# A graph layer's edge stage: edge features transposed by the host, and the edge bias added in PSUM ahead of the product with gathered rows

### What is the reference?

```python
h = jnp.maximum(_layernorm(x, axis=-1), 0.0)
node_t = h @ W_node + b_node
edge_t = edge_attr_128 @ W_edge + b_edge
messages = node_t[src] * edge_t
aggregated = jax.ops.segment_sum(messages, dst, num_segments=6250)
out = x + aggregated @ W_out + b_out
```

### What does the change do?

The host lays `edge_attr` out as groups of 1024 edges by 128 features, already transposed, and `src`, `dst` and `x` by tile. The turning of edges and of indices on TensorE goes, with ScalarE's copies. `ps_E` has four banks instead of two; VectorE adds the bias in place in the bank and then writes `msg` as bank times gathered rows, and the one-hot compares with a copy of the iota that lies in PSUM. The bias of the next pair is added ahead of a multiply. The clearing of `aggT` on GpSimd moves to the start of the kernel, the loads of `x` move from GpSimd's queue to SyncE's, and the node stage is written out in one flat loop. The gathers, 1612 of 128 rows, are issued as before.

```diff
-        e_sb = sb("e_sb", [P, 2, TPG * K])
-        eT_sb = sb("eT_sb", [P, 2, 4, P])
+        e_sb = sb("e_sb", [P, 2, GE])
...
-        ps_E = [ps(f"ps_E{i}", [P, 2, D]) for i in range(2)]
+        ps_E = [ps(f"ps_E{i}", [P, 2, D]) for i in range(4)]
         ps_A = [ps(f"ps_A{i}", [P, H, 256]) for i in range(2)]
-        ps_B = [ps(f"ps_B{i}", [P, BW]) for i in range(2)]
+        ps_B = ps("ps_B", [P, BW])
+        ps_I = ps("ps_I", [P, BW])
...
-                sp.wait_ge(e_turned, 2 * g - 2)
-                sp.dma_start(e_sb[:, s, :].rearrange("p (c n) -> p c n", c=2),
-                             edge_attr[bass.ds(g * GE, GE), :].rearrange("(c p j) k -> p c (j k)", c=2, j=4)
-                             ).then_inc(e_loaded[s], 16)
+                sp.wait_ge(edge_mm, 4 * g - 4)
+                sp.dma_start(e_sb[:, s, :].rearrange("k (a e) -> k a e", a=1),
+                             edge[bass.ds(g, 1), :, :].rearrange("a k e -> k a e")).then_inc(e_loaded[s], 16)
...
-            pool.wait_ge(idx_turned, 8)
-            pool.memset(aggT[:], 0.0).then_inc(consts_set, 1)
...
+            pool.memset(base_all[:, KQ:4 * IT], 0).then_inc(consts_set, 1)
+            pool.memset(aggT[:], 0.0).then_inc(agg_zero, 1)
...
+            nc.scalar.copy(ps_I[:, 0:WIN], iota_w[:, 0:WIN]).then_inc(iota_shown, 1)
...
                 nc.vector.tensor_tensor(sel[:, u % 2, :, :],
-                                        iota_w[:, 0:WIN].unsqueeze(1).to_broadcast([P, 4, WIN]),
-                                        rel[:, 4 * u:4 * u + 4, bass.ds(i, 1)].to_broadcast([P, 4, WIN]),
+                                        ps_I[:, 0:WIN].unsqueeze(1).to_broadcast([P, 4, WIN]),
+                                        rel[:, bass.ds(16 * i + 4 * u, 4)].unsqueeze(2).to_broadcast([P, 4, WIN]),
                                         ALU.is_equal).then_inc(sel_ready, 1)
...
-                nc.vector.tensor_tensor(msg[:, 2 * (u % 2) + r, :, :], ps_E[r][:], bias2[:, 1, :, :], ALU.add
+                nc.vector.tensor_tensor(ps_E[j % 4][0:TE], ps_E[j % 4][0:TE], bias2[0:TE, 1, :, :], ALU.add
                                         ).then_inc(edge_added, 1)
...
-                nc.vector.tensor_tensor(msg[:, q, :, :], msg[:, q, :, :], gathered[:, s, 2 * q:2 * q + 2, :], ALU.mult
+                nc.vector.tensor_tensor(msg[0:TE, q, :, :], ps_E[q][0:TE], gathered[0:TE, s, 2 * q:2 * q + 2, :], ALU.mult
                                         ).then_inc(msg_ready, 1)
...
                 for u in range(3 if last else 4):
-                    add_bias(i, u, 0)
                     one_hot(i, u)
+                    add_bias(i, 2 * u + 1)
                     multiply(i, u, 0)
-                    if not (isinstance(i, int) and i == FIRST and u == 0):
+                    if not (isinstance(i, int) and i == 0 and u == 0):
                         flush(*((i, u - 1) if u else (i - 1, 3)))
-                    add_bias(i, u, 1)
-                    if u % 2 == 1 and not last:
-                        stage_indices(i, u // 2)
+                    if u < 3:
+                        if not (last and u == 2):
+                            add_bias(i, 2 * u + 2)
+                    else:
+                        add_bias(i + 1, 0)
                     multiply(i, u, 1)
+                    if u % 2 == 1 and not last:
+                        stage_indices(i, u // 2)
...
-                    last = nc.tensor.transpose(ps_T[u % 2][:, t, :], e_sb[:, s, j * K:(j + 1) * K], ident[:])
-                last.then_inc(e_turned, 1)
...
+                if not (isinstance(i, int) and i == 0 and j < 4):
+                    pe.wait_ge(msg_ready, m - 3)
                 for t in range(2):
-                    last = nc.tensor.matmul(ps_E[r][:, t, :], eT_sb[:, u % 2, 2 * r + t, :], we_sb[:],
+                    c = 2 * (j % 4) + t
+                    last = nc.tensor.matmul(ps_E[j % 4][0:TE, t, :], e_sb[:, (j // 4) % 2, c * TE:(c + 1) * TE], we_sb[:],
                                             start=True, stop=True)
                 last.then_inc(edge_mm, 1)
...
+                for j in range(8):
+                    edge_product(i, j + 2)
+                    sum_pair(i, j)
...
+    edge = edge.reshape(tiles // TPG, TPG * TE, k).transpose(0, 2, 1)
```

More of the change, by code:

```diff
@@ L23, with gnn_program @@
 import numpy as np
-def gnn_program(nc, x, src, dst, edge_attr, w_node, b_node, w_edge, b_edge, w_out, b_out, out):
+TE = 128
+TPG = 8
+QUAD = 4 * TE
+def gnn_program(nc, x, src, dst, base, edge, w_node, b_node, w_edge, b_edge, w_out, b_out, out):
     import concourse.bass as bass
@@ L36, in gnn_program @@
     P = 128
-    N, D = x.shape
-    E, K = edge_attr.shape
+    N, D = out.shape
+    G, K, GE = edge.shape
     H = D // P
     EPS = 1e-5
[L41 to L47, removed]
+    NTILE = src.shape[1]
+    KQ = base.shape[1]
     WIN = 80
-    IE = 2 * GE
+    IT = -(-KQ // 4)
+    PAIRS = 2 * KQ
     NT = -(-N // P)
@@ L152, in gnn_program @@
         flag_ready = sem("flag_ready")
-        x_loaded = [sem(f"x_loaded{z}") for z in range(2)]
+        iota_shown = sem("iota_shown")
+        x_loaded = [sem(f"x_loaded{c}") for c in range(NQ)]
         stats_done = sem("stats_done")
@@ L225, in _, with load_x @@
         def _(sp):
+            def load_x(c):
+                t, n = chunk(c)
+                sp.dma_start(xt(t, n), x[:, t * D:(t + n) * D]).then_inc(x_loaded[c], 16)
+            load_x(0)
             sp.dma_start(wn_sb[:], w_node.rearrange("(h p) d -> p h d", p=P)).then_inc(wn_loaded, 16)
[L228 to L234, removed]
+            for t in range(2):
+                sp.dma_start(bias2[:, 0, t, :], b_node.rearrange("(a d) -> a d", a=1).to_broadcast([P, D])
+                             ).then_inc(bias_loaded, 16)
+            for c in range(1, 4):
+                load_x(c)
+            sp.dma_start(dst_i[:], dst).then_inc(dst_loaded, 16)
+            sp.dma_start(base_all[:, 0:KQ], base.to_broadcast([P, KQ])).then_inc(base_loaded, 16)
+            for c in range(4, 8):
+                load_x(c)
+            sp.dma_start(src_all[:], src).then_inc(idx_loaded, 16)
+            for c in range(8, NQ):
+                load_x(c)
+            for k, b in ((1, b_edge), (2, b_out)):
                 for t in range(2):
@@ L240, in _ @@
             for s in range(2):
-                sp.dma_start(e_sb[:, s, :].rearrange("p (c n) -> p c n", c=2),
-                             edge_attr[s * GE:(s + 1) * GE, :].rearrange("(c p j) k -> p c (j k)", c=2, j=4)
-                             ).then_inc(e_loaded[s], 16)
-            def store_pair(i, u):
-                v = 4 * i + u
-                sp.wait_ge(node_copied, v + 1)
[L249 to L254, removed]
+                sp.dma_start(e_sb[:, s, :], edge[s]).then_inc(e_loaded[s], 16)
+            for v in range(NPAIR):
+                sp.wait_ge(node_copied, v + 1)
+                sp.dma_start(rows_of(node_table, 2 * v, 2), msg[:, v % 2, :, :]).then_inc(node_stored[v % 2], 16)
             sp.wait_ge(node_copied, NPAIR + 1)
@@ L280, in _ @@
             with sp.If(flag > 0):
[L281 to L295, removed]
+                with sp.Fori(0, G) as g:
+                    with sp.Fori(0, TPG) as j:
+                        sp.wait_ge(g_go, g * TPG + j + 1)
+                        sp.dma_start(e_sb[:, 0, 0:TE].rearrange("k (a e) -> k a e", a=1),
+                                     edge[bass.ds(g, 1), :, bass.ds(j * TE, TE)].rearrange("a k e -> k a e")
+                                     ).then_inc(g_loaded, 16)
             sp.wait_ge(last_ready, 1)
@@ L378, in _ @@
             gather(IT - 1, 0)
-            gather(IT - 1, 1, TT)
+            gather(IT - 1, 1, 4)
             pool.wait_ge(flag_ready, 1)
@@ L384, in _ @@
             with pool.If(flag > 0):
-                def gather_tile(tau):
-                    pool.wait_ge(g_loaded, 64 * (tau + 1))
+                with pool.Fori(0, NTILE) as tau:
+                    pool.wait_ge(g_go, tau + 1)
                     pool.sem_inc(g_turn, 1)
-                    pool.indirect_dma_start(out=gathered[:, 0, 0, :], out_offset=None, in_=node_table,
-                                            in_offset=bass.IndirectOffsetOnAxis(ap=s_idx[:, 0:1], axis=0)
+                    pool.indirect_dma_start(out=gathered[0:TE, 0, 0, :], out_offset=None, in_=node_table,
+                                            in_offset=bass.IndirectOffsetOnAxis(ap=s_idx[0:TE, 0:1], axis=0)
@@ L390, in gather_tile, with deviation @@
                                             ).then_inc(g_rows, 16)
-                with pool.Fori(0, -(-E // P)) as tau:
-                    gather_tile(tau)
         @block.scalar
         def _(act):
-            def deviation(i, z):
-                act.wait_ge(moments_done, 2 * i + z + 1)
-                nc.scalar.activation(std[:, z, :], mv[:, z, :, 1], ACT.Sqrt, bias=eps_col[:, 0:1]).then_inc(std_done, 1)
-            def normalise(i, u):
```

(227 more changed lines are left out.)

362 lines of the change are left out of this document (139 added, 223 removed).

### What does the profiler show before the change?

The page is one execution under the profiler, slowest core; times in us unless marked ns, Lnnn a source line. Parts: engine busy times, 40 slices in busy tenths (PEclk is TensorE's granted clock), DMA queues, the critical chain, the costliest instruction groups (busy, mean ns, idle before and its releaser), DMA issues.

```text
span 2244.4 us, 41460 instructions
## 1 busy us (share of the span) xinstructions
PE 1881.4 (84%) x11811; PEld 1556.8 (69%) x11811; DVE 1468.7 (65%) x2844; ACT 296.3 (13%) x523; POOL 1674.8 (75%) x1646
## 2 busy tenths in 40 slices
PE   5788888888888888888888888888888888888887
PEld 4676676766776776776776776766776776776776
DVE  5666666666666666666666666666666666666665
ACT  4411111111111111111111111111111111111110
POOL 4477777777777777777777777777777777777775
PEclk9899999999999999999999999999999999999998
DMA  7344544545445555555555555555555555555553
GB/s 221 107 147 146 153 150 150 154 152 152 151 155 151 151 156 150 152 154 151 151 156 152 151 155 151 150 154 152 152 154 152 152 155 151 151 153 154 152 153 97
DMA packets 149000, 339.51 MB, mean 151 GB/s; under 512 B 30158, under 2 KB 44068, under 8 KB 148782
## 3 DMA queue, kind: packets, MB, share of 16 engines
q0 software_dynamic: 79152, 217.79, 34.2%
q1 hardware_dynamic: 63574, 115.48, 15.5%
q10 hardware_dynamic: 6256, 6.03, 0.8%
HBM read 326.38 MB, written 12.80 MB: 151 GB/s over the span
## 4 chain that ended last, share of the span: by engine, by line
POOL 33%; issue 26%; DMA 23%; DVE 7%; DVEq 5%; PE 4%; POOLq 1%; ACT 0%; SPq 0%; ACTq 0%
POOL gathered L370 33%; DMA gathered<-node_table,src_stage 22%; DVE msg L636 4%; DVEq L651 4%; PE ps_E L809 1%; PE ps_E L878 1%; DMA aggT<-in_dst 1%; DVE src_stage L659 1%; PE ps_A L893 1%; DVE msg L646 1%; DVE aggT L654 1%; DVE src_stage L589 0%; DMA node_table<-msg 0%; DVEq L654 0%; DVEq L659 0%
## 5 line engine op out<-in xcount | busy, mean ns | idle before, releaser
L370 POOL DMA_INDIRECT gathered<-node_table,src_stage x1612 | 1633.1, 1013 | 507.1 <-issue 440.6
L893 PEld LDWEIGHTS ps_A<-sel,msg 128*128 128x128 f32 x6448 | 801.0, 194 | 567.8 <-DVE msg L646 544.8
L893 PE MATMUL ps_A<-sel,msg 128*128 128x80 f32 x6448 | 902.4, 284 | 307.3 <-DVE msg L646 307.1
L878 PE MATMUL ps_E<-we_sb,eT_sb 128*128 128x256 f32 x3224 | 861.4, 390 | 20.8 <-ACT eT_sb L471 20.7
L646 DVE TENSOR_TENSOR msg<-msg,gathered 128x512 f32<-128x512 f32 x806 | 558.9, 693 | 441.1 <-DMA gathered<-node_table,src_stage 433.5
L636 DVE TENSOR_TENSOR msg<-ps_E,bias 128x512 f32<-128x512 f32 x806 | 554.5, 688 | 172.1 <-PE ps_E L878 171.4
L878 PEld LDWEIGHTS ps_E<-we_sb,eT_sb 128*128 128x128 f32 x3224 | 559.8, 193 | 69.2 <-DVE msg L636 23.3
L471 ACT COPY eT_sb<-ps_T 128x512 f32<-128x512 f32 x403 | 235.6, 585 | 1721.2 <-PE ps_T L866 1721.2
L866 PE MATMUL ps_T<-ident,e_sb 128*128 128x128 f32 x1612 | 245.4, 275 | 0.0
L654 DVE TENSOR_TENSOR aggT<-aggT,ps_A 128x160 f32 x403 | 129.8, 322 | 113.0 <-issue 105.4
L625 DVE TENSOR_TENSOR sel<-iota_w,rel 128x320 f32<-128x320 f32 x403 | 195.2, 484 | 0.0
(11 more groups left out here) (67 smaller groups left out, 168.3 us busy)
## 6 DMA issues: line engine op xcount, KB each, us to landing
e_sb<-in_edge_attr SPq DMA_DIRECT2D x201, 512.0 KB
gathered<-node_table,src_stage POOLq DMA_INDIRECT x1612
x_sb<-in_x POOLq DMA_DIRECT2D x12, 512.0 KB, 5.3
node_table<-msg SPq DMA_DIRECT2D x24, 256.0 KB, 2.1
out<-out_sb ACTq DMA_DIRECT2D x23, 256.0 KB, 5.1
aggT<-in_src SPq DMA_DIRECT2D x1, 800.0 KB
aggT<-in_dst SPq DMA_DIRECT2D x1, 800.0 KB
wn_sb<-in_L_gnn_W_node SPq DMA_DIRECT2D x1, 256.0 KB, 2.8
```

The costliest lines, as they stand in the source:

```text
L370: pool.indirect_dma_start(out=gathered[:, s, j, :], out_offset=None, in_=node_table, in_offset=bass.IndirectOffsetOnAxis(ap=src_stage[:, s ...
L878: last = nc.tensor.matmul(ps_E[r][:, t, :], eT_sb[:, u % 2, 2 * r + t, :], we_sb[:], start=True, stop=True)
L893: last = nc.tensor.matmul(ps_A[u % 2][:, h, 0:WIN], msg[:, 2 * (u % 2) + r, t, h * P:(h + 1) * P], sel[:, u % 2, 2 * r + t, :], start=(r = ...
```

### What were the times without the change?

| | before |
|---|---|
| time, median of 3 runs | 2238.22 us (2229.85 to 2238.28) |
| span of the profiled execution | 2244.4 us |
| PE busy | 1881.4 us (84%), granted clock 0.98 from 102 to 2226 us |
| of that, turning edge tiles (L866) | 245.4 us in 1612 matmuls |
| DVE busy | 1468.7 us (65%) |
| POOL busy | 1674.8 us (75%) |
| ACT busy | 296.3 us (13%) |
| the chain that ended last | POOL 33%, issue 26%, DMA 23%, DVE 7%, PE 4% |

### Did it help?

The kernel now needs 3.5% less time.

| | before | changed |
|---|---|---|
| time, median of 4 runs | 2238.25 us (2229.85 to 2240.55) | 2159.61 us (2156.82 to 2161.17) |
| span of the profiled execution | 2244.4 us | 2158.2 us |
| gathers, first to last start | 102.0 to 2224.8 us | 94.5 to 2139.7 us |
| gathers over 1.05 us | 383 | 4 |
| GpSimd gaps over 0.35 us between gathers | 0 | 22 |

The ratio is 0.965, with a 95% interval of 0.9631 to 0.967: faster by 3.5%.

What follows compares the result with a forecast made beforehand. The prediction took GpSimd's chain of 1612 gathers to bound the edge stage. From 2238 us it took 106 for shorter gathers and 12 at the start, and added 4 for index copies: 2124 us, range 2100 to 2160.

Steps and rivals of the forecast that it cites:

- What bounds the stage: Edge stage: GpSimd's 1612 gathers, 0.30 us apart, set the end; removing TensorE's 245 us of turning is by itself worth nothing.
- What became shorter: Edge stage: gathers no longer held back by all-SBUF VectorE operations fall to their median, 1612 times 0.066 us, 106 us saved.
- the next limit: Edge stage: gathers at 0.947 and 0.30 us take about 2010 us, TensorE about 1640, VectorE about 1470.
- The start: Ahead of the first gather: indices no longer turned and aggT's clearing moved to the start save 12 us of 102.
- The 4 us left for small copies of indices: Edge stage: VectorE's small index copies still lie in SBUF, so 4 us was added to the forecast for them.
- The rival that the product out of PSUM would hold gathers back too: Edge stage: PSUM multiply and in-place add also delay gathers, 250 us more, about 2374 us; chance of slower 0.03.

### Why the kernel became faster, and by less than forecast

**What bounds the stage: right.** The prediction held that GpSimd's 1612 gathers, one behind the other with 0.30 us between them, set the end, and that TensorE's turning of the edges lay beside that chain. With the host's layout kept, no turning, and only the product's inputs put back in SBUF, the kernel took 2235.36 us, a ratio of 1.0009 (0.9985 to 1.0033) to the kernel before. So leaving out the 245 us of turning on TensorE and the copies on ScalarE was worth nothing that can be measured.

**What became shorter: right, and the main cause.** The prediction read from two gathers that a VectorE operation with both inputs in SBUF holds back a gather that begins under it, and that one with an input in PSUM does not, and it put the price at 106 us. That is the main cause: the mean gather fell from 1013 to 946 ns, 107.8 us over the 1612 gathers of the profile. The place of the product's inputs is shown to be the cause from both sides: in the kernel before, with nothing but the bias added in PSUM and the product read from there, the time was 2159.4 us, a ratio of 0.97 (0.9656 to 0.9744); and with the product's inputs put back in SBUF in the changed kernel (its VectorE code moved by 64 instructions, away from the stalls told below) the mean gather was 1015 ns again and 101.8 us were lost. The single gathers say the same. All 383 gathers over 1.05 us in the kernel before began under a VectorE operation with both inputs in SBUF, and 380 of them ended 0.81 to 0.83 us after it. In the changed kernel 392 gathers began under the multiply and 121 under the one-hot, and none of them took over 0.97 us. The Trainium skill, in "SBUF — State Buffer", section "Who interferes with whom", states that a VectorE instruction with two inputs in SBUF contends with a GpSimd instruction that reads SBUF, and that one with at most one such input, outside the modes that use two ports, does not. By that rule the gathers would be free once the product, the bias add and the one-hot each read PSUM on one side; the runs agree, with 4 gathers over 1.05 us where there were 383.

**What stood in the way: missed.** The prediction set the next limit by engines' sums, 1640 us on TensorE and 1470 on VectorE, both far below the gathers' 2010, and so took nothing for it. It had no term for the loading of code, and that is what it left out: 26 us. In the changed kernel VectorE waited 2.5 us and 2.0 us at the start of each block of 16 groups, with the instruction queue moving 116 pieces of 8 KB instead of 11, and GpSimd's gaps between gathers grew by 30.0 us. The work did not ask for it: with 64 empty instructions put ahead, so that the same loop lies elsewhere, the waits and the gaps were gone, the pieces were 11 and the time was 2133.52 us; and the kernel before, shifted by 26 so that its loop begins where the changed one's does, got 116 pieces and two waits in each block, of 2.8 and 3.2 us. Why a few instructions' shift decides it is not measured here: the loop over blocks is 273 instructions long in the changed kernel and 276 in the one before, counted in the built programs, so its length is not the reason. The Trainium skill, in "Runtime: NRT & Kernel Launch", section "Instruction fetch mechanics", says that a taken branch to code outside a window of two pages forces a fetch before execution goes on. A loop that lies across one page more at one place than at another would fit that; the runs show a stall ahead of the first operation of a pass and a second one some instructions later, but not the pages, so this stays a guess.

**Why an off-path stall reached the end.** VectorE's 4.5 us cost GpSimd only some 1.4 us a block (30.0 over 22 gaps), since gathers run ahead. They run ahead only as far as the list of indices that VectorE copies for them and the rows that its multiplies free: 17 of the 22 gaps end with such a copy, and in the shifted kernel before 20 of 22 end with a multiply. And TensorE, after standing 5 us, took 1.99 us for a pair's product (granted clock 0.79 from 990 to 1006 us) and held VectorE further. With VectorE's code moved by 64 instructions the clock still fell at times, 0.934 over the span, and no gap followed; the stall of VectorE is the cause, and what the clock adds to it was not separated.

**The start: mis-sized.** The prediction took 12 us for an earlier first gather, from the indices that are no longer turned and from the clearing of `aggT`, under which small copies of VectorE's stood for 10.28 us. Between the two profiles it was 7.5 us, 102.0 to 94.5. Even that cannot be put down to the change: in two other runs with the node stage of before the first gather began at 91.5 us, and in both the same copies took 0.24 us, ahead of the clearing. So the first gather of the node stage of before begins some 10 us earlier or later from one run to another, and the profile that the 12 us were read from had the late one. The changed node stage has a stall of its own, in its timeline:

```profile
35.15 0.69 DVE L391 TENSOR_TENSOR msg<-ps_E,bias 128x512 f32<-128x512 f32 x1 [11.31 <-DMA node_table<-msg]
```

VectorE waits 11.31 us for the first store of node rows, which stands in SyncE's queue behind the loads of `x`, the indices and the edges. That it would go with another queue was not tried.

**The sum.** Forecast were 106 and 12 us less and 4 more, 2124 us; measured were 2159.61 us, a ratio of 0.965, which lies just inside the range of 2100 to 2160. That it does is in part luck, since nothing in the range stood for stalls of VectorE. In the profiles the gathers are 107.8 us less, the first one starts 7.5 us earlier, the gaps are 30.0 us more and the part behind the last gather 1.1 us less. The 4 us left for small copies of indices did not come: no gather that began under one took over 0.95 us. Of the 36 us between forecast and result 30.0 are thus the gaps (26 by the kernel with its code moved) and 4.5 the start, and 6.9 us went the other way (the copies, the gathers, the tail). Some 8 more come from the basis: the profile of the kernel before, from which the price was read, spans 2244.4 us, longer than any of its timed runs (2220.18 to 2241.29), so that the spans differ by 86.2 us and the medians by 78.6. The rival that the product out of PSUM would hold gathers back too, with 2374 us, did not come true.

### What carries over to other kernels?

Where GpSimd's indirect gathers follow each other without a wait, look at which of VectorE's operations run as a gather begins: here the 383 gathers held longest by one with both inputs in SBUF took 0.26 us more on the mean, and the same multiply with one input in PSUM cost them nothing and ran as fast (684 ns against 693). Compare a row's mean with its median first; here 66 ns times 1612 was the gain, and the 245 us of matmuls that went showed none. After a rewrite, look for waits for nothing at a loop's start together with transfers on the instruction queue, and move the code by some empty instructions before any other theory.

### What was not expected of the hardware?

The place of VectorE's code alone moved the time by 26 us (2159.61 against 2133.52): 105 more pieces of 8 KB, about five for each pass of the loop over blocks, with stalls of 2.5 and 2.0 us. And only a gather's beginning is held: in the kernel before, 194 multiplies with both inputs in SBUF began 0.1 us or more into a gather and ran wholly inside it, and they took their usual 0.68 to 0.69 us. One that began 0.02 us ahead of a gather took 0.74 us and left the gather at 0.95. The other way round, a gather can hold VectorE's small copy of indices: in the changed kernel 41 copies that began 0.53 to 0.73 us into a gather took 0.2 to 0.41 us instead of 0.16, and each ended with the gather.
